# Graph layers: another order of buckets, conversions and the flag's read

**Profiler page.** The page is one execution under the profiler, slowest core; times in us unless marked ns, Lnnn a source line. Parts: engine busy times, 40 slices in busy tenths (PEclk is TensorE's granted clock), DMA queues, the critical chain, the costliest instruction groups (busy, mean ns, idle before and its releaser), DMA issues. The chain is left out here.

```text
span 2293.2 us, 44871 instructions
## 1 busy us (share of the span) xinstructions
PE 2192.8 (96%) x13036; PEld 1881.2 (82%) x13040; DVE 1502.4 (66%) x3372; ACT 1217.4 (53%) x2244; POOL 1209.9 (53%) x1721
## 2 busy tenths in 40 slices
PE   2989998999999999999999999999999999999898
PEld 2437886878778989989889898998989989889776
DVE  4813996353846776766766767667676676766666
ACT  1122113242337667666676766676676667667421
POOL 0387107786415555555555555555555555555223
PEclk7999999999999999999999999999999999999899
DMA  8232001010266323333332333333233333333131
GB/s 217 74 78 49 1 0 43 3 44 3 60 199 169 65 61 63 64 59 64 62 65 60 61 65 62 64 64 61 62 59 65 63 64 64 62 59 66 26 95 45
DMA packets 81519, 149.80 MB, mean 65 GB/s; under 512 B 20229, under 2 KB 20695, under 8 KB 81460
## 3 DMA queue, kind: packets, MB, share of 16 engines
q0 software_dynamic: 47248, 93.38, 21.4%
q1 hardware_dynamic: 34212, 55.67, 8.0%
HBM read 128.90 MB, written 19.71 MB: 65 GB/s over the span
## 5 line engine op out<-in xcount | busy, mean ns | idle before, releaser
L1654 ACT ACTIVATE b_bank<-c_bias 128x512 f32<-128x512 f32 x528 | 315.9, 598 | 15.1 <-PE b_bank L1766 5.2
L145 POOL DMA_INDIRECT s_attrs<-k_attrs,k_row_i x170 | 225.4, 1326 | 165.7 <-POOLq L2220 114.9
L1587 DVE CUSTOM_DVE_ANT_0 b_bank<-b_bank,c_p,k_floor 128x512 f32<-128x512 f32 x176 | 132.5, 753 | 255.7 <-PE b_bank L1788 254.8
L1432 POOL DMA_INDIRECT c_from_src<-s_dst_table,c_at_nodes x173 | 278.6, 1610 | 32.0 <-issue 32.0
L1843 PE MATMUL b_bank<-k_m_hi,c_pt_hi 128*128 128x512 f32 x704 | 293.8, 417 | 0.0
L1419 POOL DMA_INDIRECT c_from_src<-s_mesh_table,c_at_nodes x176 | 202.2, 1149 | 152.3 <-POOL c_at_nodes L1415 144.2
L1844 PE MATMUL b_bank<-k_m_lo,c_pt_hi 128*128 128x512 f32 x704 | 277.9, 395 | 0.0
L1845 PE MATMUL b_bank<-k_m_hi,c_pt_lo 128*128 128x512 f32 x704 | 274.0, 389 | 0.0
L1438 POOL TENSOR_TENSOR c_dev<-c_var,k_half 128x1 f32<-128x1 f32 x176 | 99.7, 566 | 327.1 <-DVE c_var L1569 327.1
L1725 ACT ACTIVATE c_h<-c_from_src 128x512 f32<-128x512 f32 x176 | 111.2, 632 | 263.3 <-DVE c_from_src L1608 263.3
L1786 PE MATMUL b_bank<-c_m_hi,c_ht_hi 128*128 128x384 f32 x704 | 222.5, 316 | 6.3 <-DVE c_ht_lo L1574 6.0
(11 more groups left out here) (352 smaller groups left out, 5859.8 us busy)
## 6 DMA issues: line engine op xcount, KB each, us to landing
k_w<-in_L_gnn_Ws_self_dram SPq DMA_DIRECT2D x3, 1024.0 KB, 6.8
k_w<-in_L_gnn_Ws_neigh_dram SPq DMA_DIRECT2D x3, 1024.0 KB, 10.8
c_from_src<-s_mesh_table,c_at_nodes POOLq DMA_INDIRECT x176, 3.5
c_from_src<-s_dst_table,c_at_nodes POOLq DMA_INDIRECT x173, 4.7
s_attrs<-k_attrs,k_row_i POOLq DMA_INDIRECT x170, 2.6
a_mesh<-in_L_gnn_mesh_nfeat_dram SPq DMA_DIRECT2D x10, 224.0 KB
k_h<-in_x_dram SPq DMA_DIRECT2D x1, 2240.0 KB
s_mesh_table<-a_mesh_out SPq DMA_DIRECT2D x10, 224.0 KB
```

What stands on the lines that cost most here:

```text
L145: return pool.indirect_dma_start(scratch["attrs"], bass.IndirectOffsetOnAxis(ap=k["row_i"][0:EP, c:c + 1], axis=0), k["attrs"][0:EP, A4 * ...
L1432: pool.indirect_dma_start(from_src[u][:], None, scratch["dst_head" if head else "dst_table"], bass.IndirectOffsetOnAxis(ap=at_nodes[u][:, ...
L1587: dve.tensor_tensor_reduce(var1_bank[:], var1_bank[:], p[u % 2][:], 1.0 / D, k["floor"][:, 0:1], ALU.mult, ALU.add, var[u][:, 0:1]).then_i ...
L1654: act.activation(bank[:], bias[:, m, :], ACT.Copy).then_inc(bank_set, 1)
```

**Old kernel.**

- median time: 2294.68 us
- profiled execution: time, span: 2294.92 us, 2293.2 us
- TensorE busy (matmuls): 2192.8 us, 96%
- VectorE / ScalarE / GpSimd busy: 1502.4 / 1217.4 / 1209.9 us
- TensorE's mean granted clock: 0.985
- TensorE busy between 345 and 385 us (first sums): 4.82 + 8.63 + 9.00 + 8.49 of 40 us
- granted clock in those four stretches: 0.89, 0.77, 1.00, 1.00

**Computes.**

```python
# x [1250, 512]; src, dst [21250]; three layers, float32
deg = segment_sum(ones, dst);  inv_deg = 1 / clip(deg, 1)
h = x
for l in range(3):
    neigh = segment_sum(h[src], dst) * inv_deg
    h = h @ Ws_self[l] + neigh @ Ws_neigh[l] + bs[l]
    if l != 2: h = relu(h)
x = layernorm(x + h)
# then the edge network: for every edge e = mlp(attr);
# e_new = mlp([e, mesh[src], x[dst]]) + e; agg = segment_sum(e_new, dst)
# x = layernorm(x + mlp([x, agg]) + x)
```

**Modification.** Layer 1 takes the buckets in the order 0, 9, 8, ..., 1, and the sums take the parts of `u` in the order in which the layer before made them. ScalarE converts the first counts of the next layer ahead of its work on the ninth product; the weights are converted behind the next bucket's counts, in steps 4 and 6 of layer 1 and 2 and 4 of the others. VectorE mixes before it subtracts for the next bucket. The flag's small matmul stands behind the first four matmuls of the first sum, its read where both stood before.

```diff
+SPLIT_AT = ((4, 6), (2, 4), (2, 4))
+ORDER = ((0, *range(NB - 1, 0, -1)), tuple(range(NB - 1, -1, -1)), tuple(range(NB)))
...
     def node(q, i):
-        return i if q == LAST else NB - 1 - i
+        return ORDER[q][i]
...
         for q in range(LAYERS):
             rest(q, 0)
             for i in range(NB):
-                if q == 0 and node(q, i) >= 3:
-                    own_counts(node(q, i) - 2)
-                if i + 1 < NB:
-                    rest(q, i + 1)
                 if i == NB - 2:
                     for j in range(EARLY):
                         low(q, j)
                 mix(q, i)
-                if i in (2, 4):
-                    split(q, i // 2 - 1)
+                if q == 0 and i and node(q, i) >= 3:
+                    own_counts(node(q, i) - 2)
+                if i + 1 < NB:
+                    rest(q, i + 1)
+                if i in SPLIT_AT[q]:
+                    split(q, SPLIT_AT[q].index(i))
...
         def convert(q, i):
             g = NB * q + i
-            if q == 0:
-                act.wait_ge(counts_ok, min(i + 1, NB - 1))
+            if q == 0 and i:
+                act.wait_ge(counts_ok, min(i, NB - 1))
...
         for q in range(LAYERS):
-            convert(q, 0)
+            if q == 0:
+                convert(q, 0)
             for i in range(NB):
                 if i + 1 < NB:
                     convert(q, i + 1)
+                if i in SPLIT_AT[q]:
+                    need(act, w_in, 32 * q)
+                    need(act, prod_mm, NB * q)
+                    j = SPLIT_AT[q].index(i)
+                    act.activation(w_hi[j][:], w[j][:], ACT.Copy).then_inc(w_hi_ok, 1)
...
-                if i in (1, 3):
-                    need(act, w_in, 32 * q)
-                    need(act, prod_mm, NB * q)
-                    j = i // 2
-                    act.activation(w_hi[j][:], w[j][:], ACT.Copy).then_inc(w_hi_ok, 1)
             for i in range(NB):
...
+                if q < LAST and i == NB - 2:
+                    convert(q + 1, 0)
                 if q < LAST:
                     act.wait_ge(prod_mm, g + 1)
...
-            for s in reversed(range(NB)):
+            for j, s in enumerate(ORDER[q - 1] if q else range(NB)):
...
-                if s == 1:
+                if j == 1 and inexact is None:
+                    pe.wait_ge(many_ok, 2)
+                    pe.matmul(turn_bank[0][0:1, 0:2], many[:, 0:1], ones[:], start=True, stop=True).then_inc(many_mm, 1)
+                if j == NB - 2:
                     if i == 0:
                         need(pe, u_lo_ok, NB * q)
                     if inexact is None:
-                        inexact = read_flag()
+                        pe.wait_ge(many_read, 1)
+                        inexact = pe.value_load(many_i[0:1, 0:1], min_val=0, max_val=P)
```

More of the change, by code:

```diff
@@ L1208, in add_up @@
             need(pe, mixed_ok, g - 1)
-            for s in reversed(range(NB)):
+            for j, s in enumerate(ORDER[q - 1] if q else range(NB)):
                 high = a_hi[u][:, s * P:(s + 1) * P]
-                pe.matmul(sum_bank[u][:], high, u_hi[:, s, :], start=(s == NB - 1), stop=False, skip_group_check=True)
-                last = pe.matmul(sum_bank[u][:], high, u_lo[:, s, :], start=False, stop=(s == 0), skip_group_check=True)
-                if s == 1:
+                pe.matmul(sum_bank[u][:], high, u_hi[:, s, :], start=(j == 0), stop=False, skip_group_check=True)
+                last = pe.matmul(sum_bank[u][:], high, u_lo[:, s, :], start=False, stop=(j == NB - 1), skip_group_check=True)
+                if j == 1 and inexact is None:
+                    pe.wait_ge(many_ok, 2)
+                    pe.matmul(turn_bank[0][0:1, 0:2], many[:, 0:1], ones[:], start=True, stop=True).then_inc(many_mm, 1)
+                if j == NB - 2:
                     if i == 0:
@@ L1224, in add_up @@
             return inexact
[L1226 to L1230, removed]
         inexact = None
```

**After the run.** About level: a run takes 0.44% less time than it did.

The changed kernel took 2284.55 us (median of 6, 2282.75 to 2287.99) against 2295.76 us before (median of 6, 2293.22 to 2297.41): ratio 0.9956, 95% interval 0.9946 to 0.9966, so 8 to 12 us less. The profiled execution took 2282.75 us with a span of 2281.0 us; TensorE was busy for 2193.5 us against 2192.8, so its work is the same.

A forecast was written before the change was run, and what follows sets the result against it. The prediction took TensorE to bound the graph layers and the edge stage; gaps of 0.8 + 1.0 + 3.2 + 3.8 + 1.5 = 10.3 us were to go, giving 2284.5 us, range 2281.5 to 2289.

The forecast's parts named there:

- First counts of layers 2 and 3 converted among the last products, 3.8 us: At two layer starts ScalarE converts counts only after the last product; converted a product earlier they are ready, 3.8 us goes.
- Weights behind counts and mix first, 3.2 us in layers 1 and 2: Weight conversion (1.90 us) ahead of a count conversion costs TensorE 3.2 us over three waits; both reorderings should remove all.
- The flag, 1.0 us: Near the first sum's end: earlier product hides the round trip, the register load stays; 1.0 of 1.4 us goes.
- Bucket 0 first, 0.8 us: First sum: ScalarE's first conversion waits behind VectorE's 0.83 us subtraction, which bucket 0 doesn't need; about 0.8 us goes.
- Mix first in layer 3, 1.5 us: Placing the mix ahead of the 1.5 us remainder subtraction removes TensorE's 1.5 us of waits for the mix.
- The edge stage starts earlier and is not held by GpSimd: Edge stage, bound by TensorE, simply starts earlier; rival: GpSimd's scatter and loads set its start, 2296 us; within 0.2% 0.09.

**Why the prediction was right, and where it was not.**

The prediction summed five gaps in front of TensorE's sums to 10.3 us and gave 2284.5 us; the kernel took 2284.55 us, ratio 0.9956. The main cause of the gain is what was forecast: TensorE no longer waits inside the graph layers for ScalarE's conversions and for the flag. From the first sum to the first product of layer 3 it went from 272.91 to 262.00 us, with the same work. The total fits partly by luck, because misses of both signs nearly cancel. The flag, the counts and the two layer starts were summed to 8.0 us; the sums of layers 1 and 2 and the two starts came 10.8 us shorter, 0.6 of it by three matmuls fewer at the low clock in the first sum. In layer 3, 1.5 us were summed that never came, and 1.2 us were lost that no step foresaw.

- **First counts of layers 2 and 3 converted among the last products, 3.8 us.** Right. The profile named VectorE's low half as the releaser of both waits of 1.89 us, though it had ended half a microsecond before the matmul started. With the earlier conversion as the only change to the kernel both waits vanished, the layer starts came 2.05 and 2.06 us sooner, and the time fell from 2296.63 to 2291.6 us (ratio 0.9979, 0.997 to 0.9989). A gap costs more than its idle time: the matmuls on both sides of it stand further from it and from each other, here by 0.2 us.
- **Weights behind counts and mix first, 3.2 us in layers 1 and 2.** Right in sum; it takes one of the two, not both. With the weights' place as the only change all three waits were gone and the kernel took 2292.01 us against 2296.63; with mix first as the only change 0.17 of 3.2 us was left. The loop of mix, relu, count conversion and remainder takes 0.75 + 0.63 + 1.26 + 1.49 = 4.1 us, less than a sum of 4.5 us; only the 1.90 us of weights in it made it longer, and taking out either the weights or the remainder is enough.
- **The flag, 1.0 us.** The step that said that a load of the register would stay as idle time was wrong: in the changed kernel no idle time is seen at the read. Before, VectorE's copy of the flag was over at 361.29 us and the next matmul started at 362.48, so 1.2 of the 1.37 us came behind the copy, and they went too. The likely reason is that TensorE now has queued matmuls to work on while its sequencer reads; the trace doesn't show the queue. The step of 1.56 us from the flag's matmul to the next one is an ordinary 0.23; the small matmul costs about 0.4 us in its new place. With the flag's product early as the only change the first layer's sums took 3.2 us less: about the 1.37 us, the first wait for counts of 1.00 us, 0.6 us by three matmuls fewer at the low clock, and 0.2 us beside the idle times. VectorE's early start removes that wait for counts, which the prediction had put down to the weights. The two parts overlap there: layer 1's sums gain 3.8 us by the weights' place alone, 3.2 us by the flag alone and 5.3 us in the changed kernel.
- **Bucket 0 first, 0.8 us.** Right by the traces: from VectorE's first operation of the stage to TensorE's first sum it is 352.85 - 351.54 = 1.31 us, before 354.04 - 351.86 = 2.18: 0.87 us. It wasn't run by itself, so that this came of the bucket is read from the traces and not shown by a run.
- **Mix first in layer 3, 1.5 us.** Wrong; nothing was gained. Both waits are there (0.65 and 0.84 us, before 0.66 and 0.88), and layer 3's sums take 48.27 us, before 48.37. The step that failed took the 1.5 us remainder as removed from the way to each mix. In layer 3 VectorE also normalises and is busy for 27.7 of 30 us, before and after, and there an order inside the loop only moves operations round: between the second and the fifth mix stand three remainders in either order, so the time from one to the other is the same. Before, then after, on VectorE's timeline (second mix of layer 3, then fifth):

```profile
587.95 0.75 DVE L1040 SCALAR_TENSOR_TENSOR b_mixed<-b_bank,b_inv_degree,k_h 125x512 f32<-125x512 f32 x1 [1.73 <-PE b_bank L1212]
...
605.82 0.74 DVE L1040 SCALAR_TENSOR_TENSOR b_mixed<-b_bank,b_inv_degree,k_h 125x512 f32<-125x512 f32 x1
```

```profile
575.87 0.75 DVE L1042 SCALAR_TENSOR_TENSOR b_mixed<-b_bank,b_inv_degree,k_h 125x512 f32<-125x512 f32 x1 [2.38 <-PE b_bank L1217]
...
593.73 0.74 DVE L1042 SCALAR_TENSOR_TENSOR b_mixed<-b_bank,b_inv_degree,k_h 125x512 f32<-125x512 f32 x1
```

  605.82 - 587.95 = 17.87 us and 593.73 - 575.87 = 17.86 us, while TensorE makes three sums in 13.6 us. With the remainder of layer 3 cut to 2 of 1280 columns both waits vanished and layer 3's sums took 46.26 us: the load, not the order, is what counts there.
- **Not foreseen: a wait of 0.99 us ahead of the third product of layer 3.** Up to the last mix the new order has one remainder more on VectorE, which then comes 1.4 us later to that product's low half. With VectorE's old order put back in layer 3 alone the wait was gone; with mix first as the only change to the kernel before it appeared (1.05 us). GpSimd has a part in it: the load of the edge attributes that it issues stands ahead of the power of the variance that VectorE's last normalisation needs, and VectorE waits 2.15 us for that, 1.58 with the old order and 0.64 in the steps before. These 1.5 us too much are more than TensorE's wait, so by this estimate it would also go if GpSimd took the power first; no run did that. The wait gives back part of the gain: at the first product of layer 3 the changed kernel was 12.1 us ahead of the one before, at the third 638.91 - 628.05 = 10.9.
- **The edge stage starts earlier and is not held by GpSimd.** Right, apart from the part that GpSimd has in the wait just told. From the first product of layer 3 to the end of the span it is 1666.2 us before and after, but that is luck: the 1.2 us lost ahead of the third product stay lost until the last product, and there the clock gives them back. The first and the last matmul of that product, before and then after:

```profile
2280.52 0.50 PE L2156 MATMUL d_node_bank<-d_m_hi,d_nt_hi 128*125 128x512 f32 x1 [3.01 <-DVE d_nt_lo L2010]
...
2284.73 0.40 PE L2158 MATMUL d_node_bank<-d_m_hi,d_nt_lo 128*125 128x512 f32 x1
```

```profile
2269.93 0.50 PE L2159 MATMUL d_node_bank<-d_m_hi,d_nt_hi 128*125 128x512 f32 x1 [3.01 <-DVE d_nt_lo L2013]
...
2272.60 0.39 PE L2161 MATMUL d_node_bank<-d_m_hi,d_nt_lo 128*125 128x512 f32 x1
```

  At its start the changed kernel is 10.6 us ahead, near the 10.3 forecast. Then the same twelve matmuls take 4.21 us from the first start to the last before, where seven run at the low clock, and 2.67 us after, where none does. So 1.5 us of the 12.2 us between the two profiled spans are no gain of the change.

The Trainium skill's page Perfetto Trace Analysis (Optimization Strategy) advises finding the gaps on the engine that is to be kept busy and making what they wait for complete sooner. The traces here agree: TensorE's busy time did not change (2192.8 and 2193.5 us), and with its gaps made shorter it came to the last layer's first product 12.1 us sooner.

**What to carry to other kernels.**

On the engine that bounds a stage, sum the gaps by what ends last, and check a named releaser against the others that end within the half microsecond before the wait ends; whatever can be made ready among the last operations of the stage before costs nothing there. Changing the order inside a loop helped where VectorE had idle time in each round; where it was busy nearly all the time, only less work helped, and one more operation ahead of the loop's last result cost 1.2 us. When parts of a change loosen the same loop, measure them by stage times in the trace: they overlap, and a microsecond is less than the spread of the whole time. Before two spans are compared, look at where the clock fell in each.

**What the runs showed of the hardware.**

- The granted clock can fall after a short wait, and some time after it, not at it. In the kernel with mix first as its only change, TensorE waited 1.89 us, ran six matmuls at full speed (0.23 us from start to start but for the first, 2.4 GHz) and then eight at 0.43 us (granted clock 0.66 over 469 to 474 us, falling to the level of 1.2 GHz for part of it); again seven at the start of layer 3. That is 3.0 us lost beside two waits. Three other kernels with the same two waits showed no fall in their profiles, so such a wait doesn't bring it each time; that the wait is its cause is read from where it stands and not shown. The last product of the kernel stands behind a wait of 3.01 us in all eight profiles: in six of them matmuls there ran at the low clock, 1.5 us in all in the kernel before, and in two, the changed kernel and mix first, none did. Removing the waits removes that chance as well; what this was worth in the timed runs can't be told from one profile of each kernel. The Trainium skill's page TensorE: Matmul & The Clock Gate (What's actually happening) says that the gate follows how busy TensorE has been recently and that what it watches does not start anew with the kernel; that the same waits did and did not bring a fall agrees with it.
- After the change of stage, where TensorE stands for 4.3 to 5.4 us, the first sum starts at the low clock, and how many of its matmuls run slow differed from 6 to 12 between the eight profiles, 0.2 us each. This is a spread of over a microsecond that no part of the change explains.
- A register read and a branch in the middle of a sum cost TensorE no idle time that the trace shows, once the value is there; the same read right behind its own product stood in an idle time of 1.37 us, 1.2 of it after VectorE's copy had ended.
